# Routing in six steps, and the experts of the last two parts as units of their own

**Profiler page.** One profiled execution on the slowest core, in us unless ns is written; L12 is line 12 of the kernel. 1 busy time (PEld: TensorE's weight loads), 2 busy tenths in 40 slices (PEclk: granted clock), 3 DMA queues, 4 the chain that ended last, 5 costly groups with the idle time before them and its releaser, 6 DMA issues. The chain is left out here.

```text
span 1174.3 us, 14526 instructions
## 1 busy us (share of the span) xinstructions
PE 852.1 (73%) x4024; PEld 555.0 (47%) x4024; DVE 797.0 (68%) x1741; ACT 637.1 (54%) x1007; POOL 710.9 (61%) x619
## 2 busy tenths in 40 slices
PE   4396786854788998778789977666868798725364
PEld 2132332321346765444566654345757688513254
DVE  5578979876857767677877787996635554656601
ACT  1467374572388889549678764334735364413331
POOL 3697878769866656987846577757106631443133
PEclk9688888976888999888899888669979699756577
DMA  9544444337443666745356556333676466200020
GB/s 284 118 119 128 125 108 118 101 96 175 116 118 117 196 190 184 227 120 141 109 156 180 145 170 190 87 89 93 196 212 198 123 168 180 64 22 12 20 73 23
DMA packets 135376, 155.26 MB, mean 132 GB/s; under 512 B 16069, under 2 KB 85822, under 8 KB 135168
## 3 DMA queue, kind: packets, MB, share of 16 engines
q1 hardware_dynamic: 128208, 138.83, 42.9%
q0 software_dynamic: 7088, 15.51, 4.2%
HBM read 134.35 MB, written 23.25 MB: 134 GB/s over the span
## 5 line engine op out<-in xcount | busy, mean ns | idle before, releaser
L559 POOL TENSOR_TENSOR ring<-chan,ring 128x512 f32<-128x512 f32 x256 | 321.7, 1275 | 169.6 <-DVE ring L1178 70.0
L917 PE MATMUL ps<-ring,consts_s 128*128 128x512 f32 x512 | 295.6, 708 | 81.0 <-POOL ring L567 80.7
L668 ACT ACT_TABLE_LOAD x175 | 224.5, 1283 | 63.2 <-PE ps L957 18.1
L707 ACT ACTIVATE ps<-chan,neg_a 128x512 f32<-128x512 f32 x256 | 175.7, 690 | 133.2 <-DVE ring L1186 65.9
L939 PE MATMUL ps<-xgT,w_s 128*112 128x128 f32 x1104 | 198.2, 305 | 51.7 <-DVE act_s L1304 29.6
L917 PEld LDWEIGHTS ps<-ring,consts_s 128*128 128x128 f32 x512 | 107.5, 226 | 211.3 <-POOL ring L567 108.2
L939 PEld LDWEIGHTS ps<-xgT,w_s 128*112 128x112 f32 x1104 | 164.1, 187 | 77.5 <-DVE act_s L1304 33.8
L567 POOL TENSOR_TENSOR ring<-ring 128x512 f32<-128x512 f32 x128 | 164.4, 1284 | 0.4
L1304 DVE TENSOR_TENSOR act_s<-ps,sg 112x384 f32<-112x384 f32 x92 | 50.7, 551 | 117.9 <-PE ps L1005 87.8
L940 PE MATMUL ps<-sel,bias_s 72*112 72x128 bf16 x552 | 126.2, 229 | 0.0
L1178 DVE TENSOR_TENSOR_SCAN ring<-ps,carry,ring 128x512 f32<-128x512 f32 x64 | 81.9, 1279 | 64.1 <-ACT ps L707 34.3
(11 more groups left out here) (231 smaller groups left out, 1196.8 us busy)
## 6 DMA issues: line engine op xcount, KB each, us to landing
ring<-bc_scratch SPq DMA_DIRECT2D x128, 512.0 KB, 5.6
w_s<-in_w SPq DMA_DIRECT2D x92, 336.0 KB, 4.0
w_s<-in_w SPq DMA_DIRECT2D x92, 168.0 KB, 4.8
xg<-token_scratch SPq DMA_DIRECT2D x20, 256.0 KB, 5.9
expert_scratch<-yo SPq DMA_DIRECT2D x20, 256.0 KB, 5.9
dispatch_scratch<-ring POOLq DMA_DIRECT2D x1, 2064.0 KB, 9.3
chan<-dispatch_scratch SPq DMA_DIRECT2D x8, 258.0 KB, 3.0
res<-in_x SPq DMA_DIRECT2D x8, 256.0 KB, 13.1
```

The costliest lines, as they stand in the source:

```text
L559: G.tensor_tensor(bx[:, g % UR, :], dtu[:, b % 2, h, :], bc[:, m % BCR, 0, :], ALU.mult)\
L668: S.preload_act_table_set(which)
L707: S.activation(dA[:, h, :], dt[:, b % 2, h, :], ACT.Exp, scale=neg_a[:, h, n:n + 1])\
L917: mm(yacc[:, h, :], ident, hc[:, (b * N + n) % CR, h, :], start=False, stop=(n == N - 1)).then_inc(acc_done, 1)
```

**Timings so far.**

- time, median of 3 runs: 1,178.59 us (1,176.33 to 1,179.28)
- the profiled execution's own time: 1,176.34 us
- its span in the profile: 1,174.3 us
- TensorE busy, matmuls: 852.1 us, 73%
- VectorE busy: 797.0 us, 68%
- GpSimd busy: 710.9 us, 61%
- ScalarE busy: 637.1 us, 54%
- routing scatter, 64 indirect DMAs: 67.0 us of GpSimd, 1,048 ns each
- gather of results, 64 indirect DMAs: 68.8 us of GpSimd, 1,074 ns each

**Computes.**

```python
x = x + mamba(layernorm(x))          # selective scan, 256 channels, 16 states
h = layernorm(x)
route = h @ router_w                 # 8 experts
w, sel = top_k(route, 2); w = softmax(w)
for e in range(8):
    a, g = split(h @ W1[e] + b1[e])  # 2 x 336
    out += cw[:, e] * ((a * silu(g)) @ W2[e] + b2[e])
x = x + out
x = x + gated_linear_attention(layernorm(x))   # decay scan along the tokens
x = x + moe(layernorm(x))            # top 1 of 8 experts, capacity 256
```

**Patch.** Routing of a part takes six steps instead of eleven. The scatter issues four indirect DMAs a step instead of two. The eight parts form five units instead of four batches: three of two parts with 23 tiles each, and parts 6 and 7 alone with 15 tiles each, since every expert's rows are padded to whole tiles. The steps of tiles, gathers, attention and dispatch are worked out from the routing; attention of a part begins one step behind its combine, at least eleven steps behind that of the part before. The slot and expert tables have a place for each unit. There are six places for gated products instead of five. For space, `xd` lies in `xn_a`, `x2n` in `num`, while `tokT` has its own place.

By the table the tiles run in steps 63 to 85, 95 to 117, 127 to 149, 150 to 164 and 165 to 179 (before: 74 to 96, 106 to 128, 138 to 160, 170 to 192); attention of part 7 begins in step 194 (before 215), its dispatch stage in 213 (before 237), and there are 226 steps (before 257).

```diff
-    NTL = (2 * T + E * (TR - 1)) // TR
     GRP = 4
-    NG = -(-NTL // GRP)
...
-    W1R, W2R, AR, BCR, UR = 4, 2 * GRP, GRP + 1, 6, 4
+    W1R, W2R, AR, BCR, UR = 4, 2 * GRP, GRP + 2, 6, 4
...
-    D_F, D_E, D_C, D_G = 18, 29, 93, 115
-    TILE0 = 14
-    TILE_AT = [TILE0 + p for p in range(NTL)]
...
-    GATHER_AT = [OUTS_AT[NG - 1] + 4, OUTS_AT[NG - 1] + 10]
-    SOONER = 5
+    UNITS = [(0, 1), (2, 3), (4, 5), (6,), (7,)]
+    NU = len(UNITS)
+    UNIT_OF = {b: u for u, unit in enumerate(UNITS) for b in unit}
+    NTL = [(2 * H * len(unit) + E * (TR - 1)) // TR for unit in UNITS]
...
+    SCAN0, D_F = 15, 18
...
+    ROUTED, TILE_STEP, OUTS_STEP, GATHER_STEP, COMBINE_STEP = [], [], [], {}, {}
+    for unit, ntl in zip(UNITS, NTL):
+        ROUTED.append(scan_at(unit[-1]) + D_F + 6)
+        first_tile = ROUTED[-1] + NT // 2 * len(unit) + 4
+        if TILE_STEP:
+            first_tile = max(first_tile, TILE_STEP[-1] + 1)
+        OUTS_STEP += [first_tile + min(m + GRP, ntl) - 1 + 2 for m in range(0, ntl, GRP)]
+        TILE_STEP += [first_tile + m for m in range(ntl)]
+        for m, b in enumerate(unit):
+            GATHER_STEP[b] = OUTS_STEP[-1] + 4 + 6 * m
+            COMBINE_STEP[b] = GATHER_STEP[b] + 5
...
+            LOAD_STEP.append(max(at, ROUTED[u] + 1 + m) if m < W1R else at)
+    ATT = []
+    for b in range(NB):
+        ATT.append(max([COMBINE_STEP[b] + 1] + [at + 11 for at in ATT[-1:]]))
+    MOE = [at + 19 for at in ATT]
+
+    STEPS = MOE[-1] + 13
...
-                first += [(n, b) for n in {1: ("out",), 5: ("ffn.T",), 7: ("route",), 9: ("pair",)}.get(k, ())]
+                first += [(n, b) for n in {0: ("out",), 2: ("ffn.T",), 3: ("route",), 4: ("pair",)}.get(k, ())]
...
-                    if k == TOKENS_AT[g] - 4:
-                        load_tokens(i, g)
+                        if t == TOKENS_STEP[g] - 3:
+                            load_tokens(u, g)
...
-                    for c in range(2):
-                        G.indirect_dma_start(
-                            out=xs_dram[i % 2],
...
+                for tt in (2 * k % NT, 2 * k % NT + 1):
                     for c in range(2):
                         G.indirect_dma_start(
+                            out=xs_dram[u % 2],
...
             def route(b, k):                      # ScalarE
+                if k == 2:
+                    rstd_of("ffn", b)
                 if k == 3:
-                    rstd_of("ffn", b)
-                if k == 6:
                     S.activation(x1nT, filled(act, "ffn.T", b), ACT.Copy).then_inc(has_read("ffn.T", b), 1)
-                if k == 9:
+                if k == 5:
...
             def route(b, k):                      # VectorE
...
-                if k == 2:
+                if k == 1:
                     bank = filled(dve, "out", b)
...
                     norm_stats("ffn", b)
+                if k == 2:
+                    newton("ffn", b)
...
-                if k == 8:
+                if k == 4:
                     bank = filled(dve, "route", b)
...
-                if k == 10:
+                if k == 5:
                     ranks_of_pairs(b, part)
                     weights_of_tokens(b)
-                    if part == PARTS - 1:
-                        slots_of_pairs(i)
+                    if b == UNITS[u][-1]:
+                        slots_of_pairs(u)
```

More of the change, by code:

```diff
@@ L65, in build_program @@
-    TOKENS_AT = [TILE_AT[GRP * g] for g in range(NG)]
-    OUTS_AT = [TILE_AT[min(GRP * g + GRP, NTL) - 1] + 2 for g in range(NG)]
-    GATHER_AT = [OUTS_AT[NG - 1] + 4, OUTS_AT[NG - 1] + 10]
-    SOONER = 5
-    LAST = 14
+    UNITS = [(0, 1), (2, 3), (4, 5), (6,), (7,)]
+    NU = len(UNITS)
+    UNIT_OF = {b: u for u, unit in enumerate(UNITS) for b in unit}
+    NTL = [(2 * H * len(unit) + E * (TR - 1)) // TR for unit in UNITS]
+    TILES = [range(sum(NTL[:u]), sum(NTL[:u + 1])) for u in range(NU)]
@@ L71, in scan_at @@
+    GROUPS = [[TILES[u][m:m + GRP] for m in range(0, NTL[u], GRP)] for u in range(NU)]
+    NG = [len(groups) for groups in GROUPS]
+    GROUP = [tiles for groups in GROUPS for tiles in groups]
+    UNIT_GROUPS = [range(sum(NG[:u]), sum(NG[:u + 1])) for u in range(NU)]
+    GROUP_OF = {j: g for g, tiles in enumerate(GROUP) for j in tiles}
+    MOST = max(NTL)
+    SCAN0, D_F = 15, 18
     def scan_at(b):
         return SCAN0 + N * b
-    STEPS = scan_at(NB - 1) + D_G + LAST + 1
+    ROUTED, TILE_STEP, OUTS_STEP, GATHER_STEP, COMBINE_STEP = [], [], [], {}, {}
@@ L76, in build_program @@
+    TOKENS_STEP = [TILE_STEP[tiles[0]] for tiles in GROUP]
+    LOAD_STEP = []
+    for u in range(NU):
+        for m, j in enumerate(TILES[u]):
+            at = TILE_STEP[j - W1R] + 1 if j >= W1R else 0
+            LOAD_STEP.append(max(at, ROUTED[u] + 1 + m) if m < W1R else at)
[4 more added lines that the diff above has]
+    STEPS = MOE[-1] + 13
     xT_dram = nc.dram_tensor("bc_scratch", (NB, 2 * N, H), F32, kind="Internal").ap()
-    xs_dram = [nc.dram_tensor(f"token_scratch{n}", (NTL * TR, D), F32, kind="Internal").ap() for n in range(2)]
@@ L78, in build_program @@
-    ys_dram = [nc.dram_tensor(f"expert_scratch{n}", (NTL * TR, D), F32, kind="Internal").ap() for n in range(2)]
+    xs_dram = [nc.dram_tensor(f"token_scratch{n}", (MOST * TR, D), F32, kind="Internal").ap() for n in range(2)]
+    ys_dram = [nc.dram_tensor(f"expert_scratch{n}", (MOST * TR, D), F32, kind="Internal").ap() for n in range(2)]
     RESID, NUMBER, WEIGHT, ROW = D, 2 * D, 2 * D + 1, 2 * D + 2
@@ L265, in build_program @@
         sel_ready = sem("sel_ready")
-        xs_scattered = [sem(f"xs_scattered{n}") for n in range(2)]
+        xs_scattered = [sem(f"xs_scattered{u}") for u in range(NU)]
         xg_loaded = [sem(f"xg_loaded{n}") for n in range(2)]
@@ L309, in parts_at, with units_at, attention_at, moe_at @@
         def parts_at(t, begin):
[L310 to L315, removed]
+            return [(b, t - scan_at(b) - begin) for b in range(NB)]
+        def units_at(t):
+            return [(u, t - ROUTED[u]) for u in range(NU)]
+        def attention_at(t):
+            return [(b, t - ATT[b]) for b in range(NB)]
+        def moe_at(t):
+            return [(b, t - MOE[b]) for b in range(NB)]
         def side_fills(t):
@@ L323, in side_fills @@
             for b, k in parts_at(t, D_F):
-                first += [(n, b) for n in {1: ("out",), 5: ("ffn.T",), 7: ("route",), 9: ("pair",)}.get(k, ())]
[L325 to L328, removed]
+                first += [(n, b) for n in {0: ("out",), 2: ("ffn.T",), 3: ("route",), 4: ("pair",)}.get(k, ())]
+            first += [("xg", g) for g in range(len(GROUP)) if t == TOKENS_STEP[g] - 2]
+            first += [("o", g) for g in range(len(GROUP)) if t == OUTS_STEP[g]]
+            for b, k in attention_at(t):
                 first += [(n, b) for n in {3: ("attn.T",), 5: ("k", "q"), 7: ("v",), 9: ("den",), 12: ("wide",),
@@ L331, in side_fills @@
                 last += [(n, b) for n in {14: ("gate",)}.get(k, ())]
-            for b, k in parts_at(t, D_G):
+            for b, k in moe_at(t):
                 first += [(n, b) for n in {3: ("moe.T",), 5: ("logits",), 7: ("rank",)}.get(k, ())]
@@ L374, in batch_part, with wait_last_two, gathered_of @@
             return x[b // PARTS, b % PARTS * H:(b % PARTS + 1) * H].rearrange("(t p) d -> p t d", p=P)
-        def group(g):
-            return range(GRP * g, min(GRP * g + GRP, NTL))
         def wait_outputs_of(eng, j):
-            n = side_no[f"o{j % NTL // GRP}", j // NTL]
+            n = side_no["o", GROUP_OF[j]]
             eng.wait_ge(side_filled[n % 2], n // 2 + 1)
-        def wait_last_two(eng, sems, i):
-            for j in (NG * i + NG - 2, NG * i + NG - 1):
-                eng.wait_ge(sems[j % 2], j // 2 * 16 + 16)
+        def wait_last_two(eng, sems, u):
+            for g in UNIT_GROUPS[u][-2:]:
+                eng.wait_ge(sems[g % 2], g // 2 * 16 + 16)
+        def gathered_of(u):
+            return (UNITS[u][-1] + 1) * 2 * NT * 16
         @block.sync
@@ L420, in load_bc, with load_weights @@
                              .to_broadcast([P, 2, H])).then_inc(bc_loaded[m % BCR], 16)
[L422 to L425, removed]
+            def load_weights(j):
+                u = next(u for u in range(NU) if j in TILES[u])
+                m = j - TILES[u][0]
+                if m == 0:
+                    sp.wait_ge(emap_ready, u + 1)
                 if j >= W1R:
@@ L447, in store_outputs @@
[L447 to L456, removed]
@@ L458, in experts, with load_tokens @@
-            def experts(i, k):
-                for g in range(NG):
-                    if k == TOKENS_AT[g] - 4:
-                        load_tokens(i, g)
[L462 to L467, removed]
+            def load_tokens(u, g):
+                if g == UNIT_GROUPS[u][0]:
+                    sp.wait_ge(xs_scattered[u], len(UNITS[u]) * 2 * NT * 16)
+                if g >= 2:
```

(150 more changed lines are left out.)

126 lines of the change are left out of this document (39 added, 87 removed).

**Outcome.** The edit cost 2.9% of the run time.

The changed kernel took 1,214.05 us (median of 4 runs, 1,206.57 to 1,220.3), the kernel before 1,177.46 us beside it: a ratio of 1.029, with a 95% interval of 1.025 to 1.033. It is slower by 36.6 us; 1,140 us were forecast. The profiled execution of the changed kernel is its shortest, 1,206.57 us with a span of 1,204.7 us, so the traces differ by 30.4 us in the span. The changed kernel's four runs lie in two pairs, near 1,207 and near 1,220 us, so a difference of a few us from its median is not certain.

The account below looks back on a forecast made before the run. No single engine was taken to bound the kernel during the scan. Scan and routing +25 us, expert work behind the scan -46 and tail -18 summed to -39 us, giving 1,140 us, range 1,112 to 1,178.

Parts of the forecast that it names:

- the sum: Whole kernel: 25 us more in the scan, 46 us less behind it, 18 us less in the tail: -39 us.
- The scan pays eleven times 1.2 us, 13 us.: In the scan: 62 tiles instead of 51, each of the eleven more lengthening it by 1.2 us, 13 us.
- The six-step routing costs perhaps 1.5 us in each of eight parts.: In the scan: routing's producers and consumers now often meet in one step; with the tiles' 13 us, 25 us together.
- Behind the scan 150 us for 196, and 18 us in the tail.: After the scan: 37 tiles and 17 us of gaps, a 46 us gain; part 6's gather among tiles saves 18 us.
- the price of 3.6 us a tile: Behind the scan: seven tiles take 25 us, 3.6 us each, so 37 tiles take 133 us.
- The rival: In-order queues stall 10 us in each of eight routings, seven tiles cost 3.6 us each: near 1,200 us; slower given 0.14.

**Why the prediction was wrong.**

The main cause: the shorter routing and the denser scatter, and the sooner start of the experts that they allow, cost the scan more than the rest of the kernel got back. The scan ended 74.5 us later (812.8 to 887.3 us), for which the sum had 25 us, and the rest of the span became 44.1 us shorter, for which it had 64. With routing and scatter as before in an otherwise changed kernel, the tiles nine steps later by the table's rule, the scan ended at 836.0 us and the kernel took 1,186.4 us instead of 1,214.1: 27.7 of the 36.6 us were gone. Two costs were also seen alone. Routing and scatter put into the kernel before, with its own steps kept, took it from 1,178.0 to 1,196.1 us. And eleven steps' sooner start of the tiles, between two kernels alike in all else (six-step routing, scatter of four, parts 6 and 7 together), took the time from 1,213.2 to 1,229.5 us: 45.8 us more in the scan, 34.4 us less behind it.

- **"The scan pays eleven times 1.2 us, 13 us."** This is the step that failed. For the eleven tiles moved into the scan, with the attention and dispatch that follow them, the scan paid the 45.8 us above. Moving the tiles alone, with the attention of the first three parts late in both kernels but for one part's five steps, was worth 29.9 us, or 2.7 us a tile. The 1.2 us were the difference of two stretches of the kernel before, 17 scans from 300 to 350 us and 14 from 600 to 650 us; but the second holds attention besides seven tiles. From 350 to 400 us the kernel before had no attention yet, 18 scans (first line) and eight tiles (second line), so the price of a tile couldn't be read from such stretches:

```profile
350.00:400.00 50.00, 21.00 (x18) 0.93 0.57 171
```

```profile
350.00:400.00 50.00, 4.39 (x8) 0.93 0.57 171
```

- **Where those 45.8 us went:** into waits on VectorE, whose queue holds the scan and the tiles' gated products in order. The gated products waited 16.9 us longer for ScalarE's silu, the scan 17.9 us longer for GpSimd's products and 4.1 us longer for ScalarE's exponentials. The tiles also bring loads of ScalarE's function table, about two each: 168 in the scan for 146. The Trainium skill, "ScalarE: Activation LUTs", section "What ACT_TABLE_LOAD costs", gives about 1,283 ns for a load, and a drain of about 1,380 ns on top; the trace agrees with 1,283 ns, but shows no such drain, as the next operation starts 12 ns behind a load in the median. That the loads are the price is not shown: no run took them away alone, and the kernel with routing and scatter as before has a scan 23.2 us longer than the kernel before with as many loads (142 for 144).
- **Left out of the sum:** attention and dispatch, which the new table also pulls into the scan. With attention of the first three parts back in its old steps the scan ended 17.2 us sooner, and the rest was 15.8 us longer.
- **"The six-step routing costs perhaps 1.5 us in each of eight parts."** About right for what was priced: in the kernel before, with its steps kept, it added about 8 us to the scan, for 12. The scatter had no term: alone in the kernel before it added about 10 us to the scan and made the kernel 1.0064 times as long. Four DMAs and the scan's own products keep GpSimd full for 8.76 us a step.
- **"Behind the scan 150 us for 196, and 18 us in the tail."** Right in kind, too large: 29.7 us were won of 46, and 14.4 of 18. The split of parts 6 and 7 does cover the routing of part 7: with the two parts together again there were 37 us without a tile and the kernel took 1,229.5 us. But the price of 3.6 us a tile took tiles as the only thing in line. With seven tiles fewer (their rows not computed) the last one came 18.2 us sooner and the span stayed the same (1,205.4 for 1,204.7 us), since attention of part 7 began no sooner.
- **The rival, stalls of 10 us in each of eight routings and seven tiles paid in full, against gains of 64 us,** was put near 1,200 us; its own terms, 80 + 25 - 64, give about 1,219. Either is near the time, but that is luck: routing and scatter together cost 18.6 us of scan in the kernel before, not 80, the gains were 44.1 us, and taking the seven added tiles out left the span as it was.

The three parts of the scan's loss, 18.6 us by routing and scatter in the kernel before, 29.9 by the tiles and 17.2 by attention and dispatch, were each measured in another surrounding and can't be added: the kernel with routing and scatter as before, in which tiles and attention are late as well, got back 51.3 of the 74.5 us, and the other 23.2 aren't assigned. Open too is the time of the table itself. The kernel with the new routing and scatter, tiles late and parts 6 and 7 together took 1,213.2 us, 17 us more than the kernel before with the same routing and scatter in its own steps, nearly all of it behind the scan; the spacing of attention, the sooner scatter, the places for gated products and the shared buffers were not tried one by one. And the changed kernel with its old routing and scatter still took 7 us more than the kernel before beside it (1,179.3 us).

**What to carry to other kernels.**

When a table is shortened so that later work moves under an earlier stage, price that work by what it does to the engines' queues there (waits for another engine in front of the stage's own work, DMA issues in the queue that feeds the stage), not by the mean pace of a stretch that already holds some of it, and count every stage that slides along. A change that fills a gap and one that moves work forward should be timed apart: here the split gained 15 us and the forward move lost 16. Removing work from one of two chains of nearly equal length gains nothing, so look which chain ends last before pricing a tile by its rate. And a load or a wait that is as long as the loss isn't its cause for that: look at what the engine that ends last was waiting for.

**What the runs showed of the hardware.**

In the rows shown, an indirect DMA of 128 rows occupies GpSimd for 0.98 to 1.03 us and is followed by a gap of 0.30 us, so that in a series they start 1.28 to 1.33 us apart, about as long as one 128x512 product on that engine (1.28 us); four a step instead of two a step, with the number of DMAs unchanged, still cost the kernel 0.64%. A function table's load on ScalarE was 1,283 ns in the mean in every kernel, and its count moved with the place of the tiles (145 against 168 in the scan) and not with their number alone.
